# Reading stored activations back 1024 columns at a time, fetching own tiles of x by another queue, and moving 16 weight sums

### Which function is being tuned?

```python
xn = _layernorm(x)
# attention, 16 heads of 128
q, k, v = xn @ Wq.T, xn @ Wk.T, xn @ Wv.T          # q, k: feature map = layer norm of x*gamma+beta
attn = where(causal, (q @ k.T) ** 2, 0); o = attn @ v / (attn.sum(-1) + EPS)
a = o @ Wo.T
# feed forward, ternary weights, 5632 inner columns
def bit_linear(x, w, g):
    xq = quantise_to_127_levels(rms_norm(x, g))
    s = 1 / mean(abs(w)); wq = clip(round(w * s), -1, 1) / s
    return xq @ wq.T
gate, up = split(bit_linear(xn, gate_w, gate_norm_w), 2)
y = bit_linear(silu(gate) * up, down_w, down_norm_w)
out = x + a + y
```

### What was edited?

Three things. The stored product of gate and up comes back in chunks of 1024 columns (the last 512 of each tile stay 512 wide), 48 chunks for 88, in three buffers of 1024 for six of 512, and its bf16 copy in two for four. The own tiles 1 to 7 of x are fetched by SyncE for GpSimd. In P1B, three of four steps have a weight sum beside them, 48 for 64; the other 16 go to VectorE in the attention, one in the second block of each head. The matmuls and the transposes stay the same in number, and so do the bytes.

```diff
 
 
     es_h.close()
-    hgr = [sb(f"hgr{i}", 512, F32, es_h, "right") for i in range(6)]
-    hqb = [sb(f"hqb{i}", 512, BF16, es_h, "right") for i in range(4)]
+    hgr = [sb(f"hgr{i}", 1024, F32, es_h, "right") for i in range(3)]
+    hqb = [sb(f"hqb{i}", 1024, BF16, es_h, "right") for i in range(2)]
     keep.append(sb("keep1", 16 * 256, F32, es_h, "right"))
     es_g.close()
     es_d = ExitStack()
...
             if tile >= 4 and (vs % 2 == 0 or tile == NT - 1):
                 ABS_1[i] = len(ABS_1)
     N_1 = len(ABS_1)
-    ABS_1B = {c: N_1 + c for c in range(64)}
-    N_S = N_1 + 64
+    ABS_1B = {c: N_1 + c - c // 4 for c in range(64) if c % 4 < 3}
+    N_S = N_1 + 48
 
     ABS_V = {}
     a_next = N_S
     for n in range(14 * NG):
-        ABS_V[n] = list(range(a_next, min(a_next + (0, 0, 0, 0, 1, 1, 2, 2)[n % NG], N_G)))
+        ABS_V[n] = list(range(a_next, min(a_next + (0, 1, 0, 0, 1, 1, 2, 2)[n % NG], N_G)))
         a_next += len(ABS_V[n])
     assert a_next == N_G and N_D == NPAIR * NOWN
 
...
 
 
     NCH = NPAIR * NOWN
-    CH_AT = {it: [c for c in range(NCH) if 2 + c // 3 == it] for it in range(4 * NOWN + 1)}
+    NWIDE = NPAIR // 2 * NOWN
+    NBACK = NWIDE + NOWN
+    CH_AT = {it: [c for c in range(NBACK) if (2 + c * 2 // 3 if c < NWIDE else 29 + (c - NWIDE) // 3) == it]
+             for it in range(4 * NOWN + 1)}
+
+    def back(c):
+
+        jc, s = divmod(c, NOWN)
+        return s, jc * 1024, 1024 if c < NWIDE else 512
 
 
     NDT = 4 * (NFI // 2)
...
             at["xqw", s] = s_xqw[1].did(sp.dma_start(out=xqsc[s][:, 8:16, :], in_=xqst[1]), 16)
 
         for c, (t, b) in enumerate(P1B):
+            if XQ_AT.get(c, NOWN) < NOWN - 1:
+                s = XQ_AT[c]
+                sp.wait_ge(dve.h, at["xqb", s])
+                at["x", NT + s + 1] = s_xw.did(
+                    sp.dma_start(out=xf[0][:], in_=xown[(s + 1) * 128:(s + 2) * 128, :]), 16)
             if c - 2 in XQ_AT:
                 store_xq(XQ_AT[c - 2])
             if c == 36:
...
             sp.wait_ge(s_hgw[k].h, s_hgw[k].n)
 
         def load_h(c):
-            jc, s = divmod(c, NOWN)
-            if c >= 6:
-                sp.wait_ge(dve.h, at["hq", c - 6])
-            at["hgr", c] = s_hgr[c % 6].did(sp.dma_start(
-                out=hgr[c % 6][:], in_=hgscr[s][:, jc * 512:(jc + 1) * 512]), 16)
+            s, col, w = back(c)
+            if c >= 3:
+                sp.wait_ge(dve.h, at["hq", c - 3])
+            at["hgr", c] = s_hgr[c % 3].did(sp.dma_start(
+                out=hgr[c % 3][:, 0:w], in_=hgscr[s][:, col:col + w]), 16)
 
         def store_a(it):
             m, s = divmod(it, NOWN)
...
 
         sp.wait_ge(dve.h, at["hmax", NCH - 1])
         sp.wait_ge(act.h, at["abs_d", NCH - 1])
-        for c in range(6):
+        for c in range(3):
             load_h(c)
         for it in range(4 * NOWN):
             if it:
                 store_a(it - 1)
             for c in CH_AT[it + 1]:
-                if c + 6 < NCH:
-                    load_h(c + 6)
+                if c + 3 < NBACK:
+                    load_h(c + 3)
         store_a(4 * NOWN - 1)
 
 
...
         load_wv(1, None)
         load_wv(2, ("v_mm", NT - 1, 0))
         load_wv(3, ("v_mm", NT - 1, 1))
-        for s in range(1, NOWN):
-            po.wait_ge(dve.h, at["xqb", s - 1])
-            at["x", NT + s] = s_xw.did(po.dma_start(out=xf[0][:], in_=xown[s * 128:(s + 1) * 128, :]), 16)
 
         def load_pair(p):
 
...
                 te.wait_ge(dve.h, at["hq", c])
                 if c >= 4:
                     te.wait_ge(dve.h, at["hqT", c - 4])
-                for k in range(4):
-                    ins = te.transpose(tp4[c % 4][:, k * 128:(k + 1) * 128], hqb[c % 4][:, k * 128:(k + 1) * 128], ident[:])
+                for k in range(back(c)[2] // 128):
+                    ins = te.transpose(tp4[c % 4][:, k * 128:(k + 1) * 128], hqb[c % 2][:, k * 128:(k + 1) * 128], ident[:])
                 at["hq_mm", c] = pe.did(ins)
 
 
...
             te.wait_ge(dve.h, at["dtern", q])
             for s in range(NOWN):
                 if q == 0 and s == 0:
-                    te.wait_ge(dve.h, at["hqT", NCH - 1])
+                    te.wait_ge(dve.h, at["hqT", NBACK - 1])
                 elif f2 == 0 and m and s % 2 == 0:
                     te.wait_ge(act.h, at["d_out", m - 1, s])
                 elif f2 == 0 and m:
...
                 at["rsd2"] = scalar1(rsd2[:], rsd2[:], thp[:, 1:2], ALU.mult)
             for c in CH_AT[it + 1]:
                 v.wait_ge(act.h, at["h8", c])
-                if c >= 4:
-                    v.wait_ge(pe.h, at["hq_mm", c - 4])
+                w = back(c)[2]
+                if c >= 2:
+                    v.wait_ge(pe.h, at["hq_mm", c - 2])
                 own()
-                at["hq", c] = did(v.tensor_single_scalar(hqb[c % 4][:], hgr[c % 6][:], CR, ALU.subtract))
+                at["hq", c] = did(v.tensor_single_scalar(hqb[c % 2][:, 0:w], hgr[c % 3][:, 0:w], CR, ALU.subtract))
             if it % 2:
                 v.wait_ge(pe.h, at["wo_mm", it])
                 if it >= 3:
...
                 own()
                 at["wo_out", it] = did(v.tensor_copy(atb[it % 3][:], wops[1][:]))
             for c in CH_AT[it]:
-                jc, s = divmod(c, NOWN)
+                s, col, w = back(c)
                 v.wait_ge(pe.h, at["hq_mm", c])
                 own()
                 at["hqT", c] = did(v.tensor_copy(
-                    hqT[:, s * INTER + jc * 512:s * INTER + (jc + 1) * 512], tp4[c % 4][:, 0:512]))
+                    hqT[:, s * INTER + col:s * INTER + col + w], tp4[c % 4][:, 0:w]))
             if it >= 4 * NOWN - 4:
                 down_chunk(it - (4 * NOWN - 4))
 
...
                 sc.wait_ge(pe.h, at["wsum_d"])
                 at["wsum", 1] = did(sc.copy(wsum[:, 1:2], d_ps[0][:, 0:1]))
             for c in CH_AT[it + 1]:
-                s = c % NOWN
+                s, _, w = back(c)
                 sc.wait_ge(dve.h, at["qsh"])
-                sc.wait_ge(s_hgr[c % 6].h, at["hgr", c])
-                at["h8", c] = did(sc.activation(hgr[c % 6][:], hgr[c % 6][:], ACT.Identity,
+                sc.wait_ge(s_hgr[c % 3].h, at["hgr", c])
+                at["h8", c] = did(sc.activation(hgr[c % 3][:, 0:w], hgr[c % 3][:, 0:w], ACT.Identity,
                                                 scale=qsh[:, s:s + 1], bias=CR))
             if it % 2 == 0:
                 sc.wait_ge(pe.h, at["wo_mm", it])
```

More of the change, by code:

```diff
@@ L121, in build_nc @@
     s_hgw = [sem(f"s_hgw{i}") for i in range(4)]
-    s_hgr = [sem(f"s_hgr{i}") for i in range(6)]
+    s_hgr = [sem(f"s_hgr{i}") for i in range(3)]
     s_aw = [sem(f"s_aw{i}") for i in range(3)]
```

### What did one profiled run look like?

How to read it: one execution, slowest core, us unless ns; L and a number is a source line. 1 busy time by engine, 2 the same in 40 slices (tenths; PEclk the granted TensorE clock), 3 DMA queues, 4 the chain that set the end, 5 groups by cost and what they waited for, 6 DMA issues and landing times.

```text
span 2562.6 us, 50708 instructions; the slowest of 8 cores (2546.2 to 2562.6 us)
## 1 busy us (share of the span) xinstructions
PE 2410.9 (94%) x13901; PEld 1202.0 (47%) x14180; DVE 1547.0 (60%) x2197; ACT 1292.6 (50%) x2263; POOL 444.0 (17%) x807
## 2 busy tenths in 40 slices
PE   5999889989999999999999789999999998899999
PEld 2555344445555555555555334444444444444444
DVE  5766035556676667767655457777676635665554
ACT  1444355435555555555555646666666544443332
POOL 0000000003333333333333311111111100011110
PEclk8999999999999999999999989999999999999999
DMA  8887877763334344333421779788888788877764
GB/s 211 253 242 220 203 231 225 245 225 111 115 114 126 116 123 125 115 115 114 119 57 49 251 256 311 248 276 270 272 265 270 218 222 221 225 228 230 215 200 152
DMA packets 182085, 498.82 MB, mean 195 GB/s; under 512 B 18880, under 2 KB 60224, under 8 KB 175936
## 3 DMA queue, kind: packets, MB, share of 16 engines
q1 hardware_dynamic: 108624, 263.54, 32.8%
q0 software_dynamic: 41904, 162.55, 22.2%
q10 hardware_dynamic: 31296, 69.48, 9.0%
HBM read 451.18 MB, written 61.08 MB: 200 GB/s over the span
## 4 chain that ended last, share of the span: by engine, by line
PE 74%; DMA 13%; DVE 6%; ACT 3%; issue 3%; ACTq 0%; DVEq 0%; POOL 0%; SPq 0%; POOLq 0%
PE j_ps L725 15%; PE d_ps L882 12%; PE gps L831 11%; PE ups L841 11%; DMA wfp<-gwt_r 8%; PE v_ps L695 7%; PE s_ps L750 5%; PE j_ps L728 4%; PE o_ps L772 4%; PE wops L857 3%; DMA wfx<-dwt_r 2%; ACT wfp L1325 2%; DMA hgr<-hgscr 1%; DMA xf<-xfull 1%; PE tp_ps L667 1%
## 5 line engine op out<-in xcount | busy, mean ns | idle before, releaser
L1390 ACT ACTIVATE s<-s_ps,rk 128x512 bf16<-128x512 f32 (+3 forms) x768 | 443.6, 581 | 320.6 <-PE s_ps L750 279.0
L725 PE MATMUL j_ps<-xnT,wkf 128*128 128x512 bf16 x1953 | 542.6, 378 | 10.9 <-issue 3.0
L695 PE MATMUL v_ps<-wvb,xnT 128*128 128x512 bf16 x1996 | 457.5, 386 | 29.0 <-ACT vst L1308 11.5
L613 POOL TENSOR_TENSOR s<-s,maskb 128x128 bf16<-128x128 bf16 x512 | 287.5, 565 | 660.1 <-ACT s L1390 644.5
L695 PEld LDWEIGHTS v_ps<-wvb,xnT 128*128 128x128 bf16 x2048 | 201.3, 99 | 269.3 <-issue 45.6
L831 PE MATMUL gps<-terng,xqT 128*128 128x512 bf16 x1378 | 319.5, 382 | 7.9 <-ACT silu L1405 5.6
L841 PE MATMUL ups<-ternu,xqT 128*128 128x512 bf16 x1381 | 316.3, 379 | 1.4
L882 PE MATMUL d_ps<-dtern,hqT 128*128 128x512 bf16 x1380 | 304.3, 380 | 3.4 <-DVE hqT L1250 2.0
L750 PE MATMUL s_ps<-qT,kT 128*128 128x512 bf16 (+3 forms) x737 | 237.8, 323 | 37.0 <-ACT rk L1384 11.3
L725 PEld LDWEIGHTS j_ps<-xnT,wkf 128*128 128x128 bf16 x2048 | 191.8, 97 | 139.9 <-issue 2.7
L772 PE MATMUL o_ps<-vt,s 128*128 128x129 bf16 x2304 | 249.5, 220 | 3.1 <-POOL s L613 2.0
(11 more groups left out here) (124 smaller groups left out, 2520.6 us busy)
## 6 DMA issues: line engine op xcount, KB each, us to landing
wfp<-gwt_r POOLq DMA_DIRECT2D x176, 512.0 KB, 6.5
wfp<-gwt_r ACTq DMA_DIRECT2D x100, 512.0 KB, 5.9
wfx<-dwt_r SPq DMA_DIRECT2D x88, 512.0 KB, 5.8
wfp<-dwt_r POOLq DMA_DIRECT2D x88, 512.0 KB, 5.8
wfp<-gwt_r SPq DMA_DIRECT2D x76, 512.0 KB, 4.0
xf<-xfull SPq DMA_DIRECT2D x32, 1024.0 KB, 7.2
hgscr<-hgb SPq DMA_DIRECT2D x88, 256.0 KB, 5.5
hgr<-hgscr SPq DMA_DIRECT2D x88, 256.0 KB, 4.4
```

Source lines behind the costliest of these rows:

```text
L613: at["mask", u] = pool.did(po.tensor_tensor(s2[u % NS2][:, 0:128], s2[u % NS2][:, 0:128], maskb[:, slot * 128:(slot + 1) * 128], ALU.mult))
L695: ins = te.matmul(v_ps[i % 4][:], xv[:, j, f, s * 128:(s + 1) * 128], wvb[m % 2][:, f * 512:(f + 1) * 512], start=(f == 0), stop=(f == 15))
L725: ins = te.matmul(j_ps[c % 2][:], wkf[h % 2][:, f * 128:(f + 1) * 128], xv[:, j, f, :], start=(f == 0), stop=(f == 15))
L1390: at["s_read", x] = did(sc.activation(s2[u % NS2][:, 0:w], s_ps[x % 2][:, 0:w], ACT.Square, scale=rk[:, c + slot:c + slot + 1]))
```

### What were the times without the change?

| what | us |
|---|---|
| time, median of 3 runs | 2566.21 (2565.07 to 2568.86) |
| the profiled execution's own time | 2564.54 |
| span of its slowest core, core 4 | 2562.6 |
| TensorE busy over the span | 2410.9 (94%) |
| ScalarE busy, VectorE busy | 1292.6, 1547.0 |
| TensorE busy in 280 to 300 and 340 to 360 (P1B) | 13.96 and 14.65 of 20, granted clock 0.83 |
| TensorE busy in 500 to 520, 520 to 540, 540 to 560 | 16.88, 16.29, 18.81 of 20 |
| TensorE busy in 2140 to 2160 and 2180 to 2200 (output projection) | 11.57 and 12.06 of 20, granted clock 0.74 and 0.83 |
| mean DMA rate, slices of 20 us from 260 to 500 | 189 to 279 GB/s, DMA share 0.68 to 0.97 |
| VectorE's sum over one chunk in the attention (L1039) | 1.220 each, x76 |
| issue to landing, tiles of x: xfull by SyncE, xown by GpSimd | median 7.2 and 10.8 |

### What was expected?

The prediction took two stages on the path that sets the end, value projection's second half (20 us) and output projection (5 us), where TensorE waits: 2566.2 - 25, about 2541 us, range 2522 to 2558.

### Faster or slower?

About level: a run takes 0.31% less time than it did.

The changed kernel takes 2557.76 to 2561.41 us (five runs, median 2560.42) beside 2565.07 to 2570.24 us of the kernel before (eight runs). The ratio is 0.9969, interval 0.9956 to 0.9981: about 8 us faster. On the chips used here some executions have cores with a lower granted clock and are longer; they are left out, and in the experiments, where they were many, the verdicts rest mainly on stage durations.

What follows compares the result with a forecast made beforehand.

Steps and rivals of the forecast that it cites:

- the readback term: Output projection: stored activations fetched in larger rows may win a better share beside the weight load; 5 us counted.
- the P1B term: Second half of the value projection: 16 of 64 chunks taken out, x fetched by SyncE; 20 us counted.
- a shorter chain: Value projection, second half: fetching x by SyncE shortens a tile's chain; counted within the 20 us, no size of its own.
- Bytes in flight stay equal: Output projection readback: three buffers of 1024 columns hold as much in flight as six of 512; no size given.
- Larger rows may win a better share: Output projection: wider transfers of stored activations may gain beside the 4 MB weight load; 5 us counted.
- The forecast way to slower: Readback: reload misses its turn every second step, sixteen misses of 2.5 us cost 40 us, near 2586 us; slower 0.06.

### Why the predicted gain was too large

The forecast was 2541 us, 25 us less than before: 20 from P1B, the second half of the value projection, and 5 from the output projection. Measured was about 8 us less, 2560 us. The main cause: the output projection lost 5.8 us (153.8 to 159.6) where a gain of 5 was counted, because two bf16 buffers are too few for the narrow chunks at its end, and P1B gave only 13.2 us (250.1 to 236.9) where 20 were counted, because, of the 22 us lost there, about 9 stay, most of it in the stage's first 60 us. Of the 17.6 us between forecast gain and the gain of these two stages (25 and 7.4), the readback term makes 10.8 and the P1B term 6.8; so the step that failed most is that the readback, with equal bytes in flight, could only gain.

**In the value stage the cause was right, and the path only in part.** The forecast said that ScalarE is held by the transfers of the weight chunks it sums, and TensorE in turn by ScalarE's evictions (11.5 us) and by quantised tiles of x (9.4 us). With 48 of 64 sums left in P1B and nothing else changed, P1B fell from 250.1 to 235.9 us, and ScalarE's wait for chunks from 74.4 to 19.5 us (means of the cores). But TensorE's wait for evictions stayed, 4.9 us before and 4.8 after. What went was its wait for quantised tiles, 12.1 to 1.5 us, out of 18.9 us of idle time that became 8.0; the other 3 us of the gain are busy time, 231.2 us before and 228.0 after, with the granted clock up from 0.98 to 0.99. VectorE finishes a tile late when the tile lands late (its waits for that fell from 61.6 to 55.0 us) and when ScalarE, behind its chunks, takes the square root late that the tile needs (19.5 to 14.6 us). How much each of the two counts was not separated. The 16 sums moved cost the attention nothing, as forecast: 923.4 us for 923.8.

**Its size was wrong, since the loss was counted over the wrong stretch and core.** The forecast took 25 us of loss from 260 to 500 us of the slowest core, and 8 us behind it. But P1B starts only near 300 us. In 280 to 300 us TensorE was busy 13.96 of 20 us before and 13.50 after: that stall is P1's, and stays. And that core had the longest P1B, 255.7 us, with a mean of 250.1. Counted over the right stretch, 64 groups of 3.45 us and eight blocks of transposes of 0.89 us make 228 us, so the mean loss was 22 us. Of these 13 came back, and after 360 us no loss is left on the slowest core of the changed kernel; 9 stay, most of it between 300 and 360 us, where TensorE is busy 17.42, 18.37 and 16.92 of 20 while the value weights arrive, ScalarE waits up to 7.7 us for one chunk, and the first tile of x is quantised.

**Fetching x by SyncE was credited with a shorter chain.** Alone it left P1B at 248.3 us, within the spread of the cores, and the time at a ratio of 1.001 (0.9967 to 1.0053); with the 48 sums it added nothing (236.1 us with both, 235.9 with the sums alone). A tile does land a little sooner (the cores' medians average 8.7 us alone by SyncE, 9.3 by GpSimd), but with 64 sums in P1B ScalarE's square root comes no sooner: VectorE's waits for tiles to land fell by 4.0 us (61.6 to 57.6), those for the root rose by 3.1 (19.5 to 22.6), and TensorE still waited 10.6 us for tiles.

**"Bytes in flight stay equal" failed at the end of the readback.** Three buffers of 1024 equal six of 512 only while the chunks are 1024 wide. The last eight chunks have 512 columns, come three to a step, and each takes a whole buffer. The forecast looked at the load buffers and passed over the bf16 copies, which went from four to two. With two, VectorE can't make the third copy of a step until TensorE has transposed the first, and the load buffer that this copy frees is refilled late, 3.8 to 4.3 us in the open. Giving the last chunks four bf16 slots brought the stage from 159.6 to 155.1 us; giving them six load slots took that refill out of the chain but brought the stage only to 158.8. Spreading the eight narrow chunks one after every five wide ones, with no buffer added, gave 154.2, and the old readback 153.4. So the two bf16 buffers are the main cause of the loss, shown by three runs. What the last 1 to 2 us are, between 155.1 and 153.4, wasn't settled; it is within the spread of the cores.

**"Larger rows may win a better share" beside the weight load failed too.** Behind the two 4 MB loads (2 MB once in bf16) the transfers took 16.02 and 16.38 us after and 16.82 and 15.59 before, both on core 0; TensorE waited 7.3 and 7.6 us there, 8.7 and 7.5 before. The Trainium skill ("DMA: Bandwidth & Descriptors", section on queues, rings and completion order) says that a DMA engine takes turns between its queues packet by packet, by which wider rows could have gained. No gain shows in this trace: the weight load itself lands 15.8 to 17.0 us after its issue, and each refill within about 1 us of it.

**The forecast way to slower**, whole chunks missing their turn in every second step, did not come. Between the stalls of core 0 the steps run at 3.45 us, with 0.45 or 0.89 us of transposes between them and no gap.

### What carries over to other kernels?

When buffers are made wider and fewer, count every ring on the path, not only the one that the transfer lands in, and count it for the remainder: a narrow last chunk takes a whole slot, so put remainders between full chunks and not together at the end, where nothing hides them. To size a gain, cut the stretch at the first instruction that the change can move, take the work that must remain from it (matmuls times their unhindered duration), and look at several cores, since the slowest core of one execution can carry the largest loss (255.7 us of P1B here, for a mean of 250.1). To learn by which path a gain comes, see which wait of the engine that sets the pace is gone, and not which is named first. When one part of a bundle gains and another loses, run each alone: the sums alone took 389.2 us in P1B and the output projection together, the whole bundle 396.5 us.

### What did the runs show of the hardware?

A refill of 512 KB and one of 256 KB both took about 16 us behind the same weight load (16.0 to 16.4 and 15.6 to 16.8 us on core 0), though they land in 5.0 and 4.1 us at that core's median. All four landed within about 1 us of the weight load, so its end seems to count and not their size; no run changed the weight load to show it.

Each stall of TensorE of some 8 us costs more than itself. Behind the two stalls of the changed kernel on core 0, of 7.3 and 7.6 us, eight transposes took 1.01 us for 0.45, and the next sixteen matmuls 4.51 and 5.58 us for 3.45, so about 2 to 3 us come on top of each stall. The granted clock was 0.50 over the transposes behind either stall, which is the lower of the two clock levels, 1.2 GHz for 2.4, and 0.78 and 0.63 over the matmuls, which began at that level.
